# Graph attention and experts: softmax row sums from two columns of ones, row maximum worked out on VectorE

## The edit

Ones beside the values, maximum on VectorE.

The high part of the values gets two more columns, filled with ones by GpSimd, so two of the three attention passes write 258 columns instead of 256, and column 256 of the result is the row sum. VectorE takes its reciprocal straight from PSUM. The accumulation in the exponential, the addition of the halves on GpSimd and the semaphore for it are gone. The negated row maximum comes from two small VectorE instructions, `max_above` and `negate_max`, instead of one on ScalarE and two on GpSimd. The buffers behind the values move by 1 KB.

```diff
         B, C, X, Z = A + 16 * K, A + 32 * K, A + 48 * K, A + 64 * K
 
-        v_hi = at("v_hi", LOW, [P, T, D], F32R)
-        v_lo = at("v_lo", LOW + 16 * K, [P, T, D], F32R)
...
             for t in range(T):
                 pool.tensor_tensor(x_sb[:, t, :], x_sb[:, t, :], fcb_rows[:, :], ALU.add).then_inc(x_biased, 1)
 
-            def total(t):
-
-                pool.wait_ge(probs_ready, 2 * t + 2)
-                pool.tensor_tensor(row_sum[:, bass.ds(t, 1)], half_sums[:, bass.ds(t, 1), 0],
-                                   half_sums[:, bass.ds(t, 1), 1], ALU.add).then_inc(sum_ready, 1)
+            pool.tensor_copy(v_hi[:, :, D:DX], ones[:, 0:2 * T].rearrange("p (t c) -> p t c", c=DX - D))\
+                .then_inc(v_ones, 1)
 
             def leaky(t, par):
 
-                pool.wait_ge(relu_ready, 3 * t + 1)
-                pool.tensor_tensor(e_max[:, par:par + 1], z_max[:, par:par + 1],
-                                   relu_max[:, par:par + 1], ALU.add).then_inc(e_max_ready, 1)
-                pool.wait_ge(e_max_ready, t + 1)
-                pool.tensor_tensor(neg_max[:, par:par + 1], e_max[:, par:par + 1], minus_one[:, :], ALU.mult)\
-                    .then_inc(neg_max_ready, 1)
                 for half in range(2):
                     cols = slice(half * N // 2, (half + 1) * N // 2)
-                    pool.wait_ge(relu_ready, 3 * t + 2 + half)
+                    pool.wait_ge(relu_ready, 2 * t + 1 + half)
                     pool.tensor_tensor(z[:, par, cols], z[:, par, cols], relu_part[:, cols], ALU.add)\
                         .then_inc(e_ready, 1)
 
@@ -429,10 +417,7 @@
             leaky(1, 1)
             with pool.Fori(1, T // 2) as k:
                 for par in range(2):
-                    total(2 * k + par - 2)
                     leaky(2 * k + par, par)
-            total(T - 2)
-            total(T - 1)
 
 
             kt = TOPK * T
...
                 act.activation(dst[:, t, :], x_sb[:, t, :], ACT.Identity, scale=rstd[:, t:t + 1],
                                bias=centre[:, t:t + 1]).then_inc(done, 1)
 
-            def relu_row(t, par):
-
-                act.wait_ge(z_ready, t + 1)
-                act.activation(relu_max[:, par:par + 1], z_max[:, par:par + 1], ACT.Relu,
-                               scale=(1 - SLOPE) / SLOPE, bias=s1_pos[:, bass.ds(t, 1)]).then_inc(relu_ready, 1)
-
             def relu(t, par, half):
 
                 cols = slice(half * N // 2, (half + 1) * N // 2)
+                if half == 0:
+                    act.wait_ge(z_ready, t + 1)
                 act.activation(relu_part[:, cols], z[:, par, cols], ACT.Relu, scale=(1 - SLOPE) / SLOPE,
                                bias=s1_pos[:, bass.ds(t, 1)]).then_inc(relu_ready, 1)
 
@@ -546,8 +527,8 @@
                     act.wait_ge(neg_max_ready, t + 1)
                 if not isinstance(t, int) or t > 1:
                     act.wait_ge(turned, 4 * t + 2 * half - 6)
-                act.activation(probs[:, par, cols], z[:, par, cols], ACT.Exp, bias=neg_max[:, par:par + 1],
-                               accum_out=half_sums[:, bass.ds(t, 1), half]).then_inc(probs_ready, 1)
+                act.activation(probs[:, par, cols], z[:, par, cols], ACT.Exp, bias=neg_max[:, par:par + 1])\
+                    .then_inc(probs_ready, 1)
 
             def round_turned(t, q):
                 act.wait_ge(turned, 4 * t + q + 1)
@@ -564,7 +545,6 @@
                 if here:
                     round_turned(t, 2)
                 if ahead:
-                    relu_row(t + 2, par)
                     relu(t + 2, par, 0)
                 if here:
                     round_turned(t, 3)
...
 
             def round_value(t):
                 act.wait_ge(v_psum, t + 1)
-                copy(v_hi[:, t, :], value_bank[t % 4][:, 0:D]).then_inc(v_hi_ready, 1)
+                copy(v_hi[:, t, 0:D], value_bank[t % 4][:, 0:D]).then_inc(v_hi_ready, 1)
 
             for t in range(0, 2):
                 round_value(t)
...
                 vec.tensor_tensor_reduce(z[:, par, :], adj_sb[:, par, :], s2_rows[:, :], 1.0, -3.0e38,
                                          ALU.add, ALU.max, z_max[:, par:par + 1]).then_inc(z_ready, 1)
 
+            def max_above(t, par):
+
+                if isinstance(t, int):
+                    vec.wait_ge(s1_ready, min(t + 1, T))
+                vec.wait_ge(z_ready, t + 1)
+                vec.tensor_scalar(max_less[:, par:par + 1], z_max[:, par:par + 1], -(1 - SLOPE) / SLOPE,
+                                  s1_pos[:, bass.ds(t, 1)], ALU.mult, ALU.subtract).then_inc(max_less_ready, 1)
+
+            def negate_max(t, par):
+
+                vec.wait_ge(max_less_ready, t + 1)
+                if not isinstance(t, int) or t > 1:
+                    vec.wait_ge(probs_ready, 2 * t - 2)
+                vec.scalar_tensor_tensor(neg_max[:, par:par + 1], max_less[:, par:par + 1], 0.0,
+                                         z_max[:, par:par + 1], ALU.min, ALU.subtract).then_inc(neg_max_ready, 1)
+
             def rest_turned(t, q):
                 vec.wait_ge(pt_hi_ready, 4 * t + q + 1)
                 vec.tensor_tensor(pt_lo[:, q, :], turn_bank[q][:, :], pt_hi[:, q, :].bitcast(F32), ALU.subtract)\
@@ -870,9 +864,8 @@
 
             def finish_rows(t, par):
 
-                vec.wait_ge(sum_ready, t + 1)
-                vec.reciprocal(row_rcp[:, bass.ds(t, 1)], row_sum[:, bass.ds(t, 1)]).then_inc(rcp_ready, 1)
                 vec.wait_ge(attn_psum, t + 1)
+                vec.reciprocal(row_rcp[:, bass.ds(t, 1)], attn_bank[par][:, D:D + 1]).then_inc(rcp_ready, 1)
                 vec.wait_ge(rcp_ready, t + 1)
                 vec.scalar_tensor_tensor(x_sb[:, bass.ds(t, 1), :], attn_bank[par][:, 0:D].unsqueeze(1),
                                          row_rcp[:, bass.ds(t, 1)], x_sb[:, bass.ds(t, 1), :],
@@ -899,15 +892,18 @@
                     rest_turned(t + 1, 0)
                 if ahead:
                     spread_s2(t + 3, 1 - par)
+                    max_above(t + 3, 1 - par)
                 if following:
                     rest_turned(t + 1, 1)
+                if ahead:
+                    negate_max(t + 3, 1 - par)
 
             def rest_value(t):
 
                 vec.wait_ge(v_hi_ready, t + 1)
                 vec.tensor_scalar(s1_pos[:, t:t + 1], value_bank[t % 4][:, D:D + 1], ab_col[:, :], 1 - SLOPE,
                                   ALU.add, ALU.mult).then_inc(s1_ready, 1)
-                vec.tensor_tensor(v_lo[:, t, :], value_bank[t % 4][:, 0:D], v_hi[:, t, :].bitcast(F32),
+                vec.tensor_tensor(v_lo[:, t, :], value_bank[t % 4][:, 0:D], v_hi[:, t, 0:D].bitcast(F32),
                                   ALU.subtract).then_inc(v_ready, 1)
 
             for t in range(2):
...
             vec.wait_ge(s2_ready, QUADS)
             masked(0)
             spread_s2(0, 0)
-            for t in range(0, 4):
+            rest_value(0)
+            max_above(0, 0)
+            rest_value(1)
+            negate_max(0, 0)
+            for t in range(2, 4):
                 rest_value(t)
             spread_s2(1, 1)
-            for t in range(4, 8):
+            max_above(1, 1)
+            rest_value(4)
+            negate_max(1, 1)
+            for t in range(5, 8):
                 rest_value(t)
             mask(2, 0, 1)
             for t in range(8, 12):
                 rest_value(t)
             masked(2)
             spread_s2(2, 0)
+            max_above(2, 0)
             rest_value(12)
+            negate_max(2, 0)
             rest_turned(0, 0)
             rest_value(13)
             rest_turned(0, 1)
             for t in range(14, T):
                 rest_value(t)
             vec.wait_ge(x_biased, T)
+            vec.wait_ge(s1_ready, T)
             for t in range(0, 2):
                 attention(t, t % 2, t // 2)
             with vec.Fori(1, T // 2 - 2) as k:
...
                 for j in range(JQ):
                     block_j = JQ * q + j
                     cols = slice(j * P, (j + 1) * P)
-                    passes = ((pt_hi, v_hi), (pt_hi, v_lo), (pt_lo, v_hi))
-                    for n, (left, right) in enumerate(passes):
-                        mm = pe.matmul(attn_bank[par][:, 0:D], left[:, q, cols], right[:, block_j, :],
+                    passes = ((pt_hi, v_hi, DX), (pt_hi, v_lo, D), (pt_lo, v_hi, DX))
+                    for n, (left, right, width) in enumerate(passes):
+                        mm = pe.matmul(attn_bank[par][:, 0:width], left[:, q, cols], right[:, block_j, :],
                                        start=(block_j == 0 and n == 0), stop=(block_j == T - 1 and n == 2))
                 if q == QUADS - 1:
                     mm.then_inc(attn_psum, 1)
```

More of the change, by code:

```diff
@@ L92, in graph_attention_experts @@
         z_max = sb("z_max", [P, 2])
-        relu_max = sb("relu_max", [P, 2])
-        e_max = sb("e_max", [P, 2])
+        max_less = sb("max_less", [P, 2])
         neg_max = sb("neg_max", [P, 2])
```

(21 more changed lines are left out.)

## The program it belongs to

```python
def gnn(h, adj, W, a_w, a_b, fc_w, fc_b):          # h = layernorm(x)
    s1 = (h @ W[:IN_C]) @ a_w
    s2 = (h @ W[IN_C:]) @ a_w
    e = s1[:, None] + s2[None, :] + a_b
    e = jnp.where(e >= 0, e, 0.2 * e)
    e = jnp.where(adj > 0, e, -9e15)
    att = softmax(e, axis=1)
    return att @ (h @ fc_w + fc_b)
x = x + gnn(layernorm(x), adj, ...)
x = x + experts(layernorm(x))                      # gate, top 2 of 8 experts, two layers with relu
```

## Baseline

| what | before |
|---|---|
| median of 3 runs (lowest, highest) | 485.8 us (485.77, 487.09) |
| profiled execution: time, span | 488.24 us, 486.5 us |
| PE busy | 451.4 us (93%) |
| DVE busy | 371.1 us (76%) |
| ACT busy | 320.3 us (66%) |
| POOL busy | 286.1 us (59%) |
| PE multiplications with v_hi, L1247: pt_hi and pt_lo | 78.4 and 72.9 us busy, 256 each |
| mean granted TensorE clock, share of full speed | 0.976 |

### Its profile

The page is one execution under the profiler, slowest core; times in us unless marked ns, Lnnn a source line. Parts: engine busy times, 40 slices in busy tenths (PEclk is TensorE's granted clock), DMA queues, the critical chain, the costliest instruction groups (busy, mean ns, idle before and its releaser), DMA issues.

```text
span 486.5 us, 11102 instructions
## 1 busy us (share of the span) xinstructions
PE 451.4 (93%) x3617; PEld 434.1 (89%) x3617; DVE 371.1 (76%) x644; ACT 320.3 (66%) x582; POOL 286.1 (59%) x258
## 2 busy tenths in 40 slices
PE   7686799999999999986999999999999999999992
PEld 7676799989999994966999999999999999999981
DVE  4987799999999782893598888787878788656680
ACT  1565788888878864102586766666666666779980
POOL 1499799999999800086415555555555544556312
PEclk9898899999999999998899999999999999999997
DMA  7415345454639009972102222212222222232000
GB/s 250 188 42 218 131 172 219 160 228 139 249 135 331 11 2 315 349 245 64 39 7 45 44 43 43 43 35 43 43 43 41 43 32 34 36 45 39 14 5 2
DMA packets 28543, 50.66 MB, mean 104 GB/s; under 512 B 3633, under 2 KB 23169, under 8 KB 26465
## 3 DMA queue, kind: packets, MB, share of 16 engines
q1 hardware_dynamic: 21024, 40.96, 23.8%
q0 software_dynamic: 7488, 9.32, 11.1%
HBM read 41.87 MB, written 9.31 MB: 105 GB/s over the span
## 4 chain that ended last, share of the span: by engine, by line
PE 47%; ACT 2%; DVE 1%; issue 1%; DMA 1%; POOLq 0%; POOL 0%; ACTq 0%; DVEq 0%
PE bank L1399 22%; PE bank L1361 18%; PE bank L1378 5%; PE bank L1344 2%; PE bank L1404 1%; ACT h_full L713 1%; DMA x_rows<-xn_dram,gather_now 1%; ACT w_full L513 0%; DVE h_lo L1120 0%; POOLq L64 0%; DVE h_hi L1118 0%; DVE w_lo L1095 0%; DVE last_lo L1095 0%; DVE w_lo L1075 0%; ACT w_hi L513 0%
## 5 line engine op out<-in xcount | busy, mean ns | idle before, releaser
L478 POOL DMA_INDIRECT out<-y_sb,add_now x39 | 71.8, 1842 | 103.3 <-ACT y_sb L723 80.8
L425 POOL TENSOR_TENSOR z<-z,relu_part 128x1024 f32<-128x1024 f32 x32 | 105.8, 3325 | 1.0 <-ACT relu_part L539 1.0
L713 ACT ACTIVATE h_full<-bank,b_cols 128x256 f32<-128x256 f32 (+1 forms) x184 | 69.8, 446 | 49.4 <-DVE h_lo L1120 47.0
L1399 PE MATMUL bank<-w_hi,h_hi 128*128 128x256 f32 x304 | 86.6, 285 | 0.9 <-DVE w_lo L1095 0.9
L513 ACT ACTIVATE w_hi<-w_sb 128x1024 fp32r x76 | 78.1, 1059 | 13.3 <-PE bank L1361 11.9
L1399 PE MATMUL bank<-w_hi,h_lo 128*128 128x256 f32 x304 | 86.0, 283 | 0.0
L1399 PE MATMUL bank<-w_lo,h_hi 128*128 128x256 f32 x304 | 86.0, 283 | 0.0
L1247 PE MATMUL bank<-v_hi,pt_hi 128*128 128x256 f32 x256 | 78.4, 306 | 5.2 <-DVE v_lo L910 2.7
L1361 PE MATMUL bank<-xt_hi,w_hi 128*128 128x256 f32 x256 | 74.9, 292 | 0.0
L1361 PE MATMUL bank<-xt_lo,w_hi 128*128 128x256 f32 x256 | 73.4, 287 | 0.0
L1361 PE MATMUL bank<-xt_hi,w_lo 128*128 128x256 f32 x256 | 73.3, 287 | 0.0
(11 more groups left out here) (192 smaller groups left out, 1088.1 us busy)
## 6 DMA issues: line engine op xcount, KB each, us to landing
adj_sb<-adj SPq DMA_DIRECT2D x16, 1024.0 KB, 4.8
w_sb<-L_ffn_W SPq DMA_DIRECT2D x16, 512.0 KB, 5.6
w_sb<-L_ffn_W SPq DMA_DIRECT2D x8, 1024.0 KB, 12.4
x_sb<-x SPq DMA_DIRECT2D x4, 512.0 KB, 5.9
out<-x_sb SPq DMA_DIRECT2D x4, 512.0 KB, 6.7
xn_dram<-xn SPq DMA_DIRECT2D x4, 512.0 KB, 5.3
x_rows<-xn_dram,gather_now POOLq DMA_INDIRECT x39, 2.9
out<-y_sb,add_now POOLq DMA_INDIRECT x39, 3.8
```

The lines of the kernel that those rows point to most:

```text
L425: pool.tensor_tensor(z[:, par, cols], z[:, par, cols], relu_part[:, cols], ALU.add)\
L478: pool.indirect_dma_start(out=out, out_offset=bass.IndirectOffsetOnAxis(ap=add_now[:, par, h:h + 1], axis=0), in_=y_sb[:, par, h, :], in_o ...
L713: act.activation(h_full[:, b % 2, i * n:(i + 1) * n], h_bank[k][:, i * n:(i + 1) * n], ACT.Relu, bias=b1_cols[:, bass.ds(e * FB + m * b + ...
L1399: mm = pe.matmul(y[:, 0:D], left[:, fb, rows], right[:, fb, :], start=(fb == 0 and right is hi and left is h_hi), stop=False)
```

## Expected

The limit was to pass from GpSimd to VectorE at nearly the same period. Loop -1 to +1 us, columns at most 1.2 us mostly in slack, before the loop +0.5, end +0.3: about +0.8, so 486.6 us, range 483.2 to 489.2.

## Timing with the edit

Change in run time: +3.1%.

The changed kernel takes 501.0 us, the median of 4 runs (500.13 to 502.53), against 486.11 us before; the ratio is 1.0306 with a 95% interval of 1.0273 to 1.034. It is slower by 3%. The profiled execution has a span of 498.9 us against 486.5 us, and nearly all of the 12.4 us lies in the attention: its multiplications start at 54.5 us (before: 53.9 us), and the last one starts at 193.4 us (before: 180.8 us).

A forecast was written before the change was run, and what follows sets the result against it.

The forecast's parts named there:

- GpSimd sets the loop before, and VectorE is almost as full: Attention loop before: a tile takes 8.28 us, set by GpSimd; VectorE's 8.29 us has 0.49 and 0.21 us idle.
- The added VectorE instructions bring its tile to 8.2 to 8.35 us: Attention loop: 0.2 us waiting for the maximum, 0.2 to 0.3 us for two instructions, a little for the reciprocal from PSUM.
- the sum: VectorE's tile in the loop: 8.29 - 0.49 = 7.80 us, plus the added work, becomes 8.2 to 8.35 us.
- GpSimd is held up by the mask, so the additions to z would be held instead: Attention loop: part of the 1.5 us a tile taken from GpSimd comes back, as the row sum's 1.17 us seems hold-up.
- VectorE's 0.49 us of waiting for the exponential is slack: Attention loop: VectorE's idle time for the exponential, 0.49 us a tile, was taken off its 8.29 us, leaving 7.80.
- The two columns cost little: TensorE's attention passes: at most 2/256 of 151 us, 1.2 us, most of it in TensorE's slack.
- Ahead of the loop six small VectorE instructions cost +0.5 us: Before the loop they stand ahead of the last value remainders, for which TensorE waits 2.9 us: perhaps +0.5 us.
- At the end the reciprocal costs +0.3 us: At the kernel's end the reciprocal stands behind the last multiplication: +0.3 us.
- The strongest other side, near 481 us: Loop: VectorE's additions vanish in gaps, 0.4 us a tile freed over 12 tiles; faster by over 0.3% had chance 0.24.

The follow-up runs named there:

- additions of 32 columns: The changed kernel, but GpSimd adds the part above the slope to only 32 of the 1024 columns of each half of z: 476.36 us, ratio 0.9781.

## Looking back

### Why the prediction was wrong

The change took 501.0 us against a forecast of 486.6 us: it is 15 us slower than the kernel before, where less than 1 us was forecast.

**The main cause** is that VectorE's mask (one instruction over 128x2048 of adj) stands still behind GpSimd's addition to z (128x1024, two a tile). In the kernel before, the mask took 1.45 us, and what waited for it was a one-column instruction on GpSimd; the additions started behind it. Moving the row maximum to VectorE puts the first addition 0.89 us ahead of the mask: the mask then takes 2.59 us and ends 1.08 us after the addition. With the maximum alone moved, and everything else as before, the kernel took 501.68 us; with the columns of ones alone 486.54 us; the kernel before took 486.7 us beside them. With the additions made to start after the mask, and the negation written so that it isn't held either, the mask took 1.22 us and the kernel 487.03 us, with all of the change in place. With that negation but without the wait the mask took 2.54 us and the kernel 498.67 us, so in that kernel the wait that puts the mask first is alone worth 11.6 us.

Point by point:

- *GpSimd sets the loop before, and VectorE is almost as full.* Right. After the change GpSimd idles about 4.2 us a tile, VectorE hardly at all, and TensorE's wait for VectorE's remainders grew from 7.0 to 20.1 us. The limit passed to VectorE as forecast. (Maximum and sign on GpSimd were read as about 0.3 us; the rows give 0.36, from 123.21 to 123.57 us.)
- *The added VectorE instructions bring its tile to 8.2 to 8.35 us.* Their size was right: 0.43 us measured, the wait for the fresh maximum included, against 0.4 to 0.5 us. In the changed kernel the tile took 9.22 us, as the sum left out what follows. With the collisions with the mask and the negation taken away it took 8.26 us; that this lies in the forecast range is in part luck, as the mask was then 0.23 us shorter than before, which the sum didn't have, and most of the idle time that it took off stayed (two points below).
- *GpSimd is held up by the mask, so the additions to z would be held instead.* This is the step that failed. I had the hold-up in one direction only: the mask holds GpSimd. I kept the mask at 1.45 us. It is the instruction that started first that holds the other, and with the maximum moved away from GpSimd the addition starts first. The cost falls on VectorE, which had just become the limit: +1.14 us a tile. The trace of the kernel before had shown the other direction too: the mask took 1.22 us ahead of the loop and 1.45 us in it, where it starts 0.36 us before the end of an addition. The Trainium skill says on the page "SBUF — State Buffer", section "SBUF: two separate sides", that the port pair which the two engines share is an exclusive lock: whichever starts first, a GpSimd instruction or a VectorE instruction in a 2-port performance mode or with two SBUF inputs, has it for the whole instruction, and the other "fully blocks". The traces agree: the mask takes 1.22 us alone and 2.59 us when it starts 0.89 us into a 2.40 us addition. The part on two SBUF inputs agrees with the negation, one column, which took 0.15 us with GpSimd idle and 1.38 us inside an addition, and 0.20 us inside one when written with one tensor input. Why the mask is held though it has one tensor input too, no run here separates.
- *VectorE's 0.49 us of waiting for the exponential is slack.* Partly wrong: in the loop 0.32 us of idle time stays after the change, which the profile puts down to the end of VectorE's own mask. What fills it is not shown: in a tile written out ahead of the loop the next instruction starts 0.03 us after the mask. Against that the maximum instruction, held by GpSimd before, became 0.42 us shorter, which the sum didn't have either.
- *The two columns cost little.* Right: a multiplication of the first pass takes 285 ns at the median against 283 ns, and the columns alone left the time as it was.
- *Ahead of the loop six small VectorE instructions cost +0.5 us.* The size came out, by luck: the multiplications start 0.6 us later, but one of the six, a negation, took 1.52 us there and ended together with an addition to z. With the negation unheld and the wait in place they start at 53.4 us, 0.5 us earlier than before, with all six there.
- *At the end the reciprocal costs +0.3 us.* About right: the residual starts 0.52 us after the start of the last multiplication, against 0.33 us before.
- *The strongest other side, near 481 us.* I had worked out only a way to faster, and gave slower a chance of 0.30 without a way to it but the instructions' own time. The one that came about followed from a fact in my own text, the hold-up, read from both sides.

**What stays open** is what tips the engines into the order with the addition first. The maximum's move takes two instructions from GpSimd and puts two on VectorE, and no run separated these. The rows show how the order before held: the relu that the first addition needs ended at 121.30 us, ahead of the mask's start at 121.71 us, but GpSimd was busy with the previous tile's additions until 122.07 us. After the change GpSimd stands idle for 3.5 us before its first addition, so the addition starts as soon as the relu is done. With the maximum's two instructions left on GpSimd the order of before held itself, as the first of them stands through the mask (1.17 us) and keeps the additions behind it.

### What to carry to other kernels

Where a one-column GpSimd instruction takes much longer beside a large VectorE instruction than alone (here 1.17 us against 0.19 us), the two engines are in each other's way; before relieving either, work out which of the large instructions then starts first, for that one held the other in the traces here. An instruction that looks like waste may be what keeps the order: fix the order with a wait before taking it away. Of the one-column instructions on VectorE here, those with one tensor and scalar columns passed inside an addition (0.20 us) where one with two tensors waited (1.38 us); the large mask, with one tensor input, waited too.

### What was not expected of the hardware

- One column can cost nearly as much as a thousand: 1.38 us for a 128x1 instruction on VectorE (two tensors), 2.24 us for a row sum on GpSimd behind the maximum instruction, against 2.40 us for an unheld addition of 1024 columns.
- GpSimd's addition to z takes 2.40 us unheld and 4.43 us when the maximum instruction gets in first. With two additions back to back VectorE's waiting maximum instruction goes in between them, in the kernel before as in the one with the wait and the one-input negation.
- Unheld, VectorE gets through a tile in 7.61 us with all the added work (additions of 32 columns), less than in any full variant. The best of these that has the whole change takes 8.26 us; 0.60 us of the difference is the maximum instruction, still held (2.88 against 2.28 us).
